# Thirty-eight slots in place of thirty-two for the phase of maxima alone

**Profiler page.** The page is one execution under the profiler, slowest core; times in us unless marked ns, Lnnn a source line. Parts: engine busy times, 40 slices in busy tenths (PEclk is TensorE's granted clock), DMA queues, the critical chain, the costliest instruction groups (busy, mean ns, idle before and its releaser), DMA issues.

```text
span 875.4 us, 10982 instructions; the slowest of 8 cores (869.8 to 875.4 us)
## 1 busy us (share of the span) xinstructions
PE 746.9 (85%) x3882; PEld 313.9 (36%) x3882; DVE 524.6 (60%) x846; ACT 480.4 (55%) x1006; POOL 153.9 (18%) x172
## 2 busy tenths in 40 slices
PE   4797977885979897999979688878997989899988
PEld 2354544532444321333423123223333433333434
DVE  6674688778935477875454876667777463521201
ACT  1554632421536544776653455566774555889672
POOL 2112432032310204110002201231111002411000
PEclk9998999795989996999999979999999999999989
DMA  6667568303120301546413030643303020420000
GB/s 200 217 187 203 164 182 145 50 1 61 19 42 1 49 0 7 133 71 100 79 65 80 1 61 1 84 85 79 49 1 49 1 37 13 85 49 2 1 0 25
DMA packets 37085, 58.60 MB, mean 67 GB/s; under 512 B 6375, under 2 KB 25191, under 8 KB 35747
## 3 DMA queue, kind: packets, MB, share of 16 engines
q1 hardware_dynamic: 31798, 43.87, 24.7%
q0 software_dynamic: 2064, 10.88, 4.6%
q10 hardware_dynamic: 3168, 3.15, 1.2%
HBM read 46.03 MB, written 11.80 MB: 66 GB/s over the span
## 4 chain that ended last, share of the span: by engine, by line
PE 62%; DVE 20%; ACT 10%; issue 5%; DMA 2%; SPq 1%; POOL 0%; ACTq 0%; DVEq 0%
PE ps L774 13%; PE ps L762 11%; DVE maxima L1396 9%; PE ps L738 7%; PE ps L928 7%; PE ps L826 6%; ACT arena L1122 4%; PE ps L941 4%; PE ps L863 2%; PE ps L896 2%; PE ps L887 2%; PE ps L875 2%; DMA b<-in_b 1%; PE ps L859 1%; PE ps L844 1%
## 5 line engine op out<-in xcount | busy, mean ns | idle before, releaser
L1396 DVE TENSOR_REDUCE maxima<-ps 128x2 f32<-128x1024 f32 x256 | 310.5, 1223 | 157.2 <-PE ps L738 156.2
L1122 ACT ACTIVATE arena<-ps 128x512 f32<-128x512 f32 x512 | 276.5, 600 | 179.3 <-PE ps L762 177.7
L762 PE MATMUL ps<-q_stage,k_stage 99*128 99x512 bf16 x512 | 164.7, 399 | 26.0 <-ACT arena L1122 14.0
L738 PE MATMUL ps<-k_max,q_max 64*128 64x512 bf16 x512 | 105.8, 412 | 47.6 <-DVE maxima L1396 37.5
L774 PE MATMUL ps<-arena,v_stage 128*32 128x512 f32 x1024 | 141.8, 627 | 0.0
L762 PEld LDWEIGHTS ps<-q_stage,k_stage 99*128 99x128 bf16 x512 | 35.7, 98 | 180.1 <-ACT arena L1122 93.9
L637 POOL TENSOR_TENSOR arena<-arena,tab 128x256 f32<-128x256 f32 x48 | 33.9, 735 | 308.5 <-issue 187.9
L826 PE MATMUL ps<-wqkv,xT 128*128 128x512 f32 x148 | 77.4, 650 | 6.5 <-issue 2.4
L738 PEld LDWEIGHTS ps<-k_max,q_max 64*128 64x128 bf16 x512 | 24.8, 94 | 144.4 <-DVE maxima L1396 90.4
L676 POOL TENSOR_TENSOR e_sb<-e_sb,rsum 128x512 f32<-128x512 f32 x38 | 39.4, 1038 | 167.4 <-DVE rsum L1488 167.4
L928 PE MATMUL ps<-e_sb,w 128*128 128x256 f32 (+3 forms) x240 | 60.8, 397 | 2.0 <-ACT e_sb L1178 2.0
(11 more groups left out here) (148 smaller groups left out, 742.5 us busy)
## 6 DMA issues: line engine op xcount, KB each, us to landing
k_stage<-k_parts SPq DMA_DIRECT2D x96, 128.0 KB, 5.7
k_parts<-k_stage SPq DMA_DIRECT2D x16, 384.0 KB, 3.6
k_max<-k_parts SPq DMA_DIRECT2D x48, 128.0 KB, 5.7
v_in<-v_tiles SPq DMA_DIRECT2D x16, 256.0 KB, 6.4
k_stage<-in_x ACTq DMA_DIRECT2D x6, 512.0 KB, 5.3
wqkv<-in_wqkv POOLq DMA_DIRECT2D x2, 1536.0 KB, 11.5
w<-in_w POOLq DMA_DIRECT2D x2, 1364.0 KB, 9.5
v_tiles<-v_in SPq DMA_DIRECT2D x4, 512.0 KB, 4.4
```

Source lines behind the costliest of these rows:

```text
L738: ins = mm(ps[:, bank + rg, :], q_max[r, hg % 2, hp, w * P:w * P + P], k_max[r, hp, ch * CQ:ch * CQ + CQ], start=True, stop=True)
L762: mm(ps[:, score_bank(hg, jt, h), :], k_stage[0:KALL, k % RING, h, at:at + P], q_stage[0:KALL, hg % 2, h, :], start=True, stop=True).then_ ...
L1122: nc.scalar.activation(probs[:, e % PROBS, :], ps[:, score_bank(hg, jt, h), :], ACT.Exp).then_inc(a_exp, 1)
L1396: v.tensor_reduce(maxima[:].rearrange("p (r x) c -> p r x c", r=2)[:, :, hp * QW + w, ch:ch + 1], ps[:, bank:bank + 2, :], AX.X, ALU.max). ...
```

**Timings so far.**

| what | value |
|---|---|
| median of 3 runs | 879.5 us (877.83 to 879.74) |
| profiled execution | 877.25 us |
| its span, slowest core | 875.4 us (cores 869.8 to 875.4) |
| TensorE (PE) busy | 746.9 us, 85% |
| VectorE (DVE) busy | 524.6 us, 60% |
| ScalarE (ACT) busy | 480.4 us, 55% |
| GpSimd (POOL) busy | 153.9 us, 18% |
| reduction of maxima (DVE L1396) | 256 times, 310.5 us, mean 1223 ns |
| exps of the scores (ACT L1122) | 512 times, 276.5 us, mean 600 ns |
| granted TensorE clock, all cores | 0.94 to 0.947 |

**Reference program.**

```python
xn = layernorm(x)                              # x: 1 x 4096 x 256
# global attention, 16 heads of 16
q, k, v = split_heads(xn @ (g_qkv * qkv_weight).T)
dots = einsum('bhid,bhjd->bhij', q, k) * 256 ** -0.5
attn = softmax(dots)
a = (attn @ v) @ (g_w * out_weight).T + g_b * out_bias
# two local layers, 8 heads of 64, windows of 128 that see themselves and the one before
for l in range(2):
    h = shift_token(y)
    q, k, v = split_heads(h @ wqkv[l])
    q, k = rotary_xpos(l2norm(q) * q_scale[l], l2norm(k) * k_scale[l])
    y = y + local_attention(q, k, v) @ wo[l]
    h = layernorm(shift_token(y)) * ln_g[l] + ln_b[l]
    a_, g_ = split(h @ w1[l] + b1[l])
    y = y + (a_ * gelu(g_)) @ w2[l] + b2[l]
out = x + a + y                                # y starts as xn
```

**Modification.** Phase 0 gets 38 slots, each with one local step. The maxima that are left after the three early ones (61) are spread over its slots 0 to 34 in place of 0 to 28; they are negated in slot 34 and transposed in slot 35. Phases 1 to 4 keep 32 slots and have 25, 22, 22 and 21 local steps in place of 26, 24, 23 and 23. The order of the local steps is the same. The three engines' loops now run over a list of slots.

```diff
-PHASES = NHG + 1
-SLOTS = PHASES * NK
+N0 = 38
+SLOTS = [(0, k) for k in range(N0)] + [(hg + 1, jt) for hg in range(NHG) for jt in range(NK)]
 PLACES = 3
-LOCAL_OF_PHASE = (32, 26, 24, 23)
+LOCAL_OF_PHASE = (38, 25, 22, 22)
...
-    sizes = [(NC - 1) * PLACES] + [NK] * PHASES
+    sizes = [(NC - 1) * PLACES, N0] + [NK] * NHG
...
-def spread_over(first, stop, total=MAXP):
+def spread_over(first, stop, size=NK, total=MAXP):
...
-    return [0] * first + [total * (k + 1) // n - total * k // n for k in range(n)] + [0] * (NK - stop)
+    return [0] * first + [total * (k + 1) // n - total * k // n for k in range(n)] + [0] * (size - stop)
...
     if phase == 0:
-        return spread_over(0, 29, MAXP - EARLY)
+        return spread_over(0, N0 - 3, N0, MAXP - EARLY)
...
-NEGATED_AT, TRANSPOSED_AT, SPREAD_AT = 28, 29, 3
+SPREAD_AT = 3
+
+
+def negated_at(phase):
+    return (NK if phase else N0) - 4
+
+
+def transposed_at(phase):
+    return (NK if phase else N0) - 3
...
-            for s in range(SLOTS):
-                phase, jt = s // NK, s % NK
+            for s, (phase, jt) in enumerate(SLOTS):
...
-                if phase == 0 and jt == NK - 1:
+                if phase == 0 and jt == N0 - 1:
                     values_spread(0)
```

More of the change, by code:

```diff
@@ L1067, in _ @@
                 maxima_taken(MAXP)
-                if jt == TRANSPOSED_AT and phase < NHG:
+                if phase < NHG and jt == transposed_at(phase):
                     max_transposed(phase)
@@ L1662, in _ @@
                 if phase < NHG:
-                    if jt == NEGATED_AT:
+                    if jt == negated_at(phase):
                         max_negated(phase)
-                    if jt == TRANSPOSED_AT:
+                    if jt == transposed_at(phase):
                         max_split(phase)
-                if phase == 0 and jt == NK - 1:
+                if phase == 0 and jt == N0 - 1:
                     values_spread(0)
```

**Outcome.** The edit cost 2.0% of the run time.

| | before | after |
|---|---|---|
| median device time | 878.66 us (877.29 to 879.74, 4 runs) | 896.38 us (894.35 to 898.13, 4 runs) |
| ratio | | 1.0205 (95% interval 1.0182 to 1.0229) |
| profiled execution | 877.25 us | 897.84 us |
| spans of the cores | 869.8 to 875.4 us | 886.0 to 896.0 us |

What follows compares the result with a forecast made beforehand. TensorE was taken to set the pace in the attention phases, neither TensorE nor VectorE throughout phase 0. Moved work cancels (14 off, 14 on); idle terms -3 -2.3 +3 give about -2.3 us, 879.5 to 877.2 us, range 871 to 884.

Steps and rivals of the forecast that it cites:

- 14 off, 14 on ... The sum therefore hangs on idle time: Six local steps move about 14 us of TensorE work from attention phases to phase 0; no computation goes away.
- Fewer maxima a slot: Phase 0: 61 maxima over 35 slots in place of 29, 1.74 a slot instead of 2.1; 3 us of waiting back.
- The wait behind the last maxima: End of phase 0, maxima transpose to first scores: fewer local products fill it, so TensorE idles some 3 us more.
- the other side's case: Shift and layernorm chain, its wait formerly shared with scores, stands bare in phase 0, adding idling; chance of slower 0.28.
- The gelu term: Gelu and table loads move to the wait between phases; 2.3 us back where two phase 1 products wait behind ScalarE's exps.
- The strongest way to the other side: Phase 0: bare chain and longer end wait lower the clock; 14 us of products cost 17 or 18; 884 us; slower 0.28.

**Why the prediction was wrong.**

The forecast was 877.2 us; the kernel took 896.4 us, a ratio of 1.0205 (1.0182 to 1.0229).

**The main cause.** The change moves the borders of the attention phases: phases 2, 3 and 4 start five, three and two local steps further on in the fixed order, so every later step meets another slot. That alone cost the time. With the six steps moved into phase 0 but all removed from phase 1, so that phases 2 to 4 held the same steps as before, phases 1 to 4 took 603.7 us against 625.0 us in the changed kernel: 21.3 us for the places of the steps alone, that is, for which phase and slot each stands in. With nothing moved into phase 0 and only these borders shifted, the kernel took 892.2 and 895.0 us, a ratio of 1.0216 (1.0108 to 1.0325), as much as the whole change.

**The step that failed** was "14 off, 14 on ... The sum therefore hangs on idle time", in which the attention phases were taken to give back TensorE's work wherever the steps fall. They gave back 1 us (626.0 to 625.0 us). The term is wrong in two ways. First, where the steps stand was not in the sum: this cost 21.3 us, of which on core 7 11.4 us is idle time (82.6 us against 71.2) and 9.9 us is the same products running longer (542.4 us busy against 532.5), at a granted clock of 0.94 to 0.97 in the four phases against 0.96 to 0.97. Second, it was mis-sized: with the borders kept, the six steps gave back 22.3 us, not 14, and 20.9 us of that was busy time of TensorE, in part because phase 1's granted clock rose with them gone, from 0.94 to 0.97. Phase 1's busy time fell by 18.8 us (150.7 to 131.9). Busy time times clock fell by 13.7 us, near the 14 of the sum, so by this estimate some 5 us went with the clock. In phase 0, whose clock rose from 0.87 to 0.90, the same instructions added 13.5 us of busy time.

**Phase 0's terms.** It grew by 19.2 us on core 7, 13.5 busy and 5.7 idle, where the sum had 14 (14 of work, 3 less, 3 more). Fewer maxima a slot was put at 3 us back: the stretch between two attention outputs fell from 97.6 to 90.6 us, and with the maxima put back into 29 slots it took 97.1 to 100.1 us, so the term was 7 us, though idle time as a whole rose. The wait behind the last maxima was put at 3 us more and was none: 8.7 us between the transpose and the first scores for 8.6, since the next tile's first step lay in the same slot and filled it. The layer norm's chain stood bare, as the other side's case said, with waits of 2.56 and 1.93 us. 

**The gelu term** (2.3 us back in phase 1, from what the prediction called two products; its row counts three waits) can't be read by itself: in phase 1 the waits of maxima products for exps fell from 2.3 to 1.9 us, but another tile's gelu now stands before its last slot, where scores waited 4.0 us. The row of the kernel before ended at 405 us besides, and phase 1 at 419 us on that core.

**The strongest way to the other side** named phase 0's clock and gave 884 us. Phase 0's clock did not fall, it rose from 0.87 to 0.90. The loss came in the later phases, which that sentence did not touch.

**What the sum was worth.** For the kernel that the prediction in effect described, work moved and all else in place, it was near: about 3 us less by the stretches of core 7 (19.2 on, 22.3 off), with core spans of 866.1 to 872.1 us against 869.8 to 875.4. That nearness is in part luck: phase 0 cost 5 us more than the sum had (19.2 for 14), and the later phases gave back 6 us more (22.3 for 16.3).

**Why places cost, as far as shown.** An inverse square root of eight dependent VectorE instructions let no reduction of maxima in for 5.5 us. The norms of tiles 3 and 4 met maxima with either borders (waits of 3.68 and 4.33 us with the old, 4.33 and 4.55 us with the new ones). Tile 5's fell where no maxima are due with the old borders and among them with the new ones, where TensorE waited 4.55 us; the 10.7 us that begin with the last 1.5 us of that wait had a mean granted clock of 0.59. This is what the Trainium skill says in "TensorE: Matmul & The Clock Gate", section "What's actually happening": the throttled state is the default, and activity releases it; the trace agrees, with 0.59 behind the wait and 1.00 in the next stretch. Halving the chains in both kernels cut the difference from 21.3 to 14.4 us, but in phases 1 and 3, and not in phase 2, where that wait lies; so long chains have a part, and that this wait has it is not shown. Slots that hold three parts of maxima and no local step are a smaller part: taking all 15 of them out of the changed kernel gave 3.5 us back, which is within the spread of that kernel's cores (621.5 to 625.1 us), and putting 16 more into the kernel with the old borders cost 7.1 us. The rest, some 10 us if the two parts add, is not assigned to single slots; that all of it is due to the places is shown, by which meeting it arises is open. The traces show where it stands: phase 3, with one step fewer, took 9.5 us more than with the old borders, 167.6 us against 158.1, while VectorE had 8.8 us more to do there (106.0 us against 97.2) and 10.3 us less in phase 4, which has no maxima. Whether that shift of work between phases costs, rather than the slots that meet, was not tried, nor which of the three borders costs most.

**What to carry to other kernels.**

When two streams of work are interleaved by a fixed table, a change of one phase's length shifts every later pairing. Move the work and keep all other pairings in one experiment, shift the pairings without the work in another: here, by the stretches of single cores, the first was 3 us faster and the second 18 us slower. Look for long dependent chains on the engine that feeds the bottleneck; to pin them to slots where that engine owes nothing is a thing to try, and was not tried here. Price moved work by what its new and old surroundings do to the clock too, not by its busy time in the old row alone.

**What the runs showed of the hardware that was not expected.**

An instruction of VectorE on 128 x 32 elements took 0.19 us alone and up to 1.19 us in the same chain while GpSimd was busy with the rotation of queries and keys. GpSimd's timeline beside the chain shown from 567.63 us on (changed kernel, core 7):

```profile
566.84 2.77 POOL L645 TENSOR_TENSOR arena<-arena,tab 128x256 f32<-128x256 f32 x4 [15.88 <-ACT arena L1105]
569.57 2.48 POOL L651 TENSOR_TENSOR arena<-arena,tab 128x512 f32<-128x512 f32 x2
```

While the first group ran (four instructions, 0.69 us each), VectorE's took 0.64 to 0.67 us, and while the second ran (1.24 us each) 1.19 us; after its end at 572.05 us they took 0.19 us again. So each of VectorE's small instructions lasted as long as one of GpSimd's. The Trainium skill, "SBUF — State Buffer", section "SBUF: two separate sides", says that the two engines share a port pair that is locked for a whole instruction and not split; the trace agrees, with 1.19 us for 0.19. Of the 5 us that the eight instructions took, this is about two thirds, by an estimate: 8 x 0.19 = 1.5 us would be left.

Half clock was a sizeable part of the cost of waiting: in the kernel with moved borders 11.4 us more idle time came with 9.9 us more busy time for the same products. Nor did it take a long wait: in phase 3 of the changed kernel core 7 had a granted clock of 0.54 from 673 to 688 us, where no wait of the 10 us before was over 1.3 us, and core 0 of the same execution had 0.98 over the whole phase for core 7's 0.95, with 163.8 us for 167.6.
